# A graph network kernel on one core: the prologue's loads reordered over two queues, the chunk bases spread by a matrix product, the node encoder written out in double-buffered batches

## The chip, the cores and the metric

The kernel runs on one core of one Trainium2 chip. The core has TensorE (PE; its weight loads are listed apart as PEld), VectorE (DVE), ScalarE (ACT), GpSimd (POOL) and SyncE (SP), and 16 DMA engines that serve all queues. Time is the device time of one execution, in microseconds (us), the median of several runs.

## The reference

Two graph networks over 3125 nodes and 103125 edges, sorted by receiver (`dst`). The first has width 64 and two message steps; the second (SAGE) has two layers.

```python
n = _ln(_mlp(node_feat, node_enc_w0, ...))      # node encoder: 16 -> 64 -> 64, layer norm
e = _ln(_mlp(edge_feat, edge_enc_w0, ...))      # edge encoder: 8 -> 64 -> 64
for s in range(2):
    ce = concatenate([e, n[senders], n[receivers]])
    e = e + _ln(_mlp(ce, edge_blk_w0[s], ...))
    agg = segment_sum(e, receivers)
    n = n + _ln(_mlp(concatenate([n, agg]), node_blk_w0[s], ...))
x = _layernorm(x + _mlp(n, dec_w0, ...))
x = _layernorm(x + sage_2(relu(sage_1(x))))
```

`_mlp` is silu(x w0 + b0) w1 + b1, `_ln` a layer norm over the 64 features.

## The kernel before, in words

Edges are worked in 101 chunks (`NCH`) of 1024, nodes in 7 blocks (`NB`) of 512, each block 4 tiles (`J`) of 128 nodes; the last block holds 53 real nodes. The engines run their own programs and meet at semaphores. The program is: a prologue, `node_phase(0)` (the node encoder), edge phase 0, `node_phase(1)`, edge phase 1, `node_phase(2)` with the decoder, two SAGE phases, and a last round. Nothing of edge phase 0 starts before the node encoder's tables are in DRAM, since its senders' rows are gathered from there (POOL, L555).

The prologue: SP issues six loads (L372 to L376): `dst_rows` and `dst_next` (101 rows of 4 KB each), `dst_em` (128 rows), all weights in one tile `packed` (128 rows, 1035 KB), and the node features twice (`x_fm`, 16 rows; `x_em`). DVE and ACT wait for all six on one semaphore (L1079, L584). DVE finds each half chunk's lowest receiver (`base_f`, its *base*) and the widths that decide between a windowed and a general edge phase (the *flag*), sends both through DRAM (L378, L380, L384 to L386) to have them as a row and on all partitions, centres the weights, makes small bias tables, and folds some weights (`folded`, L1122), for which PE makes three small products (L741, L742). Only then does the node encoder start.

`node_phase(0)` is a loop over blocks with one buffer for each stage: ACT copies the block's features (L593); PE does the first product (L749); ACT silu (L606); PE the bias row and the second product (L761, L764); ACT squares (L612); DVE the variance (L1196), a reciprocal root of 11 dependent small instructions (L1158 to L1163) and the scaling (`node_z`, L1199); PE transposes (L772); DVE writes the block's nodes twice (L1212); PE makes the two tables of the first message step (L780); ACT copies them out to `tabn` (L619); DVE cuts the receivers' table into three bf16 parts (`split_tables`, L1172 to L1189); SP stores three tensors a block (L402 to L406). ACT's L619 waits until a block's stores have landed, as `tabn` and `partn` exist once.

## Time and profile before

| | |
|---|---|
| median of 3 timed runs | 2930.33 us (2929.45 to 2930.36) |
| span of the profiled execution, first to last instruction | 2910.9 us |
| profiled execution's own device time | not recorded apart; the median is 19.4 us over the span |
| mean granted TensorE clock over the span | 0.858 |
| PE, DVE, POOL, ACT busy | 80%, 61%, 56%, 22% |
| first matmul of edge phase 0 (L852) | at 153.81 us |
| first gather of edge phase 0 (L555) | at 155.10 us |

Times in the rows count from the span's start. A row of the timeline merges instructions of one line that follow each other; a row of the windows adds up busy time in a stretch. The granted clock is 1.00 at 2.4 GHz and 0.50 at 1.2 GHz.

### The profile page before, as it was taken

The numbers are of one execution on the slowest core, as the hardware profiler recorded it, in microseconds if no ns is written. First come the engines' busy times: TensorE is split into PE (matmuls) and PEld (weight loads), VectorE is DVE, ScalarE is ACT, GpSimd is POOL, SyncE is SP. The second block draws the span as 40 slices with busy tenths as digits, with TensorE's granted clock in tenths as the row PEclk, the third lists the DMA queues.
The fourth block names the chain that finished last, engine by engine and source line by source line (L and its number), as shares of the span: only waits on it lengthen the run. The fifth ranks groups of instructions, "written<-read, shape, count | busy, mean of one in ns | idle before, by whom it ended". The sixth has DMA issues, their size and how long they took to land.

```text
span 2910.9 us, 64107 instructions
## 1 busy us (share of the span) xinstructions
PE 2332.9 (80%) x18493; PEld 1475.0 (51%) x18493; DVE 1783.9 (61%) x5758; ACT 641.4 (22%) x1051; POOL 1633.3 (56%) x1626
## 2 busy tenths in 40 slices
PE   1679989899989898775877788777877788877786
PEld 0446656565656565543444444444444443367485
DVE  3446666666666666456777777777877774433214
ACT  0123333333333333221222222212222222100100
POOL 1067777777777777307777777777777771000000
PEclk9999999999999999757999988889998886555565
DMA  1133333333333333113443343334433330066371
GB/s 43 38 71 80 79 80 79 80 79 80 80 82 80 83 79 80 47 39 94 96 98 96 94 96 97 93 94 97 98 93 94 92 94 18 3 169 170 83 223 39
DMA packets 264161, 248.29 MB, mean 85 GB/s; under 512 B 147998, under 2 KB 187040, under 8 KB 263956
## 3 DMA queue, kind: packets, MB, share of 16 engines
q1 hardware_dynamic: 212388, 194.52, 22.6%
q0 software_dynamic: 51712, 53.06, 11.8%
q8 instruction: 26, 0.43, 0.1%
q14 instruction: 35, 0.29, 0.0%
HBM read 189.04 MB, written 58.36 MB: 85 GB/s over the span
## 4 chain that ended last, share of the span: by engine, by line
PE 26%; POOL 24%; DMA 21%; issue 15%; DVE 6%; DVEq 3%; SPq 2%; ACT 2%; POOLq 0%; ACTq 0%
POOL edge_space L555 24%; DMA edge_space<-send_tab,idx_ring 12%; DMA idx_ring<-in_src_em 7%; PE ps_pre L901 3%; PE ps_seg L925 3%; PE ps_zt L843 2%; DVEq L1326 2%; PE ps_y L861 2%; PE ps_zt L992 2%; PE ps_pre L882 1%; DMA edge_space<-pairs_dram 1%; PE ps_y L764 1%; PE ps_pre L843 1%; PE ps_pre L889 1%; PE ps_misc L861 1%
## 5 line engine op out<-in xcount | busy, mean ns | idle before, releaser
L555 POOL DMA_INDIRECT edge_space<-send_tab,idx_ring x1616 | 1620.5, 1003 | 777.3 <-issue 480.1
L667 ACT ACTIVATE h_buf<-ps_pre,packed 128x512 f32<-128x512 f32 x303 | 208.2, 687 | 935.0 <-PE ps_pre L901 599.5
L1379 DVE TENSOR_REDUCE var_buf<-sq_buf 128x8 f32<-128x520 f32 x303 | 210.4, 694 | 305.5 <-ACT sq_buf L672 304.9
L882 PE MATMUL ps_pre<-ident,edge_space 128*128 128x128 f32 x808 | 141.1, 301 | 319.4 <-DMA edge_space<-send_tab,idx_ring 318.9
L925 PEld LDWEIGHTS ps_seg<-ohe_ring,edge_space 128*64 128x64 f32 x4848 | 298.9, 149 | 187.8 <-issue 180.9
L925 PE MATMUL ps_seg<-ohe_ring,edge_space 128*64 128x64 f32 x4848 | 342.5, 240 | 0.8 <-DVE agg L1407 0.8
L882 PEld LDWEIGHTS ps_pre<-ident,edge_space 128*128 128x128 f32 x808 | 93.5, 149 | 376.4 <-DMA edge_space<-send_tab,idx_ring 280.7
L901 PE MATMUL ps_pre<-e_ring,packed 128*128 128x512 f32 x404 | 263.2, 737 | 3.0 <-ACT e_ring L678 3.0
L861 PE MATMUL ps_y<-w_bd,h_buf 128*128 128x128 f32 x1624 | 246.1, 297 | 0.0
L992 PE MATMUL ps_zt<-edge_space 128*48 128x38 bf16 x5050 | 199.7, 200 | 42.0 <-DMA edge_space<-pairs_dram 15.5
L861 PEld LDWEIGHTS ps_y<-w_bd,h_buf 128*128 128x128 f32 x1624 | 206.2, 199 | 49.0 <-issue 49.0
L992 PEld LDWEIGHTS ps_zt<-edge_space 128*48 128x48 bf16 x5050 | 192.2, 123 | 49.9 <-issue 44.4
L1319 DVE TENSOR_SCALAR edge_space<-h_buf,now_key 128x950 bf16<-128x950 f16 x404 | 196.2, 493 | 10.2 <-PE ps_zt L843 6.3
L1407 DVE TENSOR_TENSOR agg<-agg,ps_seg 128x76 f32 (+1 forms) x404 | 84.6, 209 | 182.8 <-PE ps_seg L925 107.1
L1319 DVE TENSOR_SCALAR sweep_oh<-h_buf,now_key 128x950 bf16<-128x950 f16 x404 | 188.0, 469 | 0.0
L672 ACT ACTIVATE sq_buf<-ps_y 128x512 f32<-128x512 f32 x203 | 121.2, 597 | 264.7 <-PE ps_y L861 261.0
L1390 DVE SCALAR_TENSOR_TENSOR e_ring<-ps_zt,packed,e_ring 128x512 f32<-128x512 f32 x101 | 75.8, 750 | 116.7 <-PE ps_zt L869 115.4
L1330 DVE TENSOR_TENSOR agg<-agg,ps_zt 48x38 f32 x202 | 37.7, 187 | 165.1 <-PE ps_zt L992 120.0
L1384 DVE TENSOR_TENSOR edge_space<-ps_y,rstd_buf 128x512 f32<-128x512 f32 x203 | 135.5, 688 | 5.2
L1373 DVE TENSOR_TENSOR ohe_ring<-node_iota,rel_em 128x512 f32<-128x512 f32 x202 | 137.7, 682 | 0.0
L852 PE MATMUL ps_pre<-attr_ring,packed 16*128 16x512 f32 x202 | 122.7, 689 | 10.6 <-DMA attr_ring<-in_attr_fm 10.6
L1310 DVE TENSOR_TENSOR e_ring<-node_iota,dst_em 128x1024 bf16<-128x1024 f32 x101 | 122.9, 1217 | 0.0
(193 smaller groups left out, 3165.2 us busy)
## 6 DMA issues: line engine op xcount, KB each, us to landing
edge_space<-pairs_dram SPq DMA_DIRECT2D x202, 237.5 KB, 2.9
relb_ring<-rel_dram SPq DMA_DIRECT2D x202, 228.0 KB
edge_space<-send_tab,idx_ring POOLq DMA_INDIRECT x1616
e_dram<-e_ring SPq DMA_DIRECT2D x101, 256.0 KB
e_ring<-e_dram SPq DMA_DIRECT2D x101, 256.0 KB
pairs_dram<-edge_space SPq DMA_DIRECT2D x101, 237.5 KB
prw_ring<-recv_parts SPq DMA_DIRECT2D x404, 14.2 KB
attr_ring<-in_attr_fm SPq DMA_DIRECT2D x101, 32.0 KB
```

Source lines behind the costliest of these rows:

```text
L555: nc.gpsimd.indirect_dma_start(out=ring[u][:, t, :], out_offset=None, in_=tab, in_offset=bass.IndirectOffsetOnAxis(ap=idx_ring[u][:, t:t + ...
L667: nc.scalar.activation(h_buf[i], ps_pre[i][:, :], ACT.Silu, bias=bias).then_inc(h, 1)
L861: last = mm(y_bank(i, u)[:, j * P:(j + 1) * P], h_buf[i][:, j * P:(j + 1) * P], w1_bd[w][:, :], start=False, stop=j == J - 1)
L882: last = mm(ps_pre[1][:, j * P:(j + 1) * P], ring[u][:, 2 * j:2 * j + 2, :].rearrange("p t d -> p (t d)"), ident[:, :], is_transpose=ring ...
L901: mm(ps_pre[1][:, :], w_e[p][:, :], e[:, :], start=False, stop=True).then_inc(s["blk_pre"], 1)
L925: last = mm(ps_seg[at:at + rows, 2 * hf * WCOLS:(2 * hf + 1) * WCOLS], z, ohe_ring[u][:, t, :], start=j == 0, stop=j == J - 1)
L992: last = mm(ps_zt[u % 2][0:PROWS, 0:WIN], parts_flat[:, hi * PROWS:(hi + 1) * PROWS], pairs_in[u][:, hi * WIN:(hi + 1) * WIN], start=hi == ...
L1310: v.tensor_tensor(lo_oh[q], bc(node_iota[:, 0:P].unsqueeze(1), [P, TILES, P]), bc(lo_em[:, bass.ds(c * TILES, TILES)].unsqueeze(2), [P, TI ...
L1319: ins = v.tensor_scalar(pair_oh[g][:, i, :], pair_iota, now_key[q][:, t:t + 1], None, ALU.is_equal)
L1373: v.tensor_tensor(ohe_ring[u][:, :, :], bc(node_iota[:, 0:WCOLS].unsqueeze(1), [P, TILES, WCOLS]), bc(rel_em[:, bass.ds(c * TILES, TILES)] ...
L1379: v.tensor_reduce(out=var_buf[:, i, :], in_=sq_buf[i][:, :, :], axis=AX.X, op=ALU.add).then_inc(done, 1)
L1384: v.tensor_tensor(z[:, :, :], y_bank(i, u)[:, :].rearrange("p (t d) -> p t d", d=D), bc(rstd_buf[:, i, :].unsqueeze(2), [P, TILES, D]), AL ...
```

## The change

Loads. SP issues `packed`, `dst_rows`, `dst_em`; ACT's queue issues `x_fm`, `dst_next`, `x_em`. The two row tensors are padded from 101 to 112 rows (`NROW`). Each group has its own semaphore, and each reader waits only for what it reads.

Bases. Instead of going through DRAM, the bases are put on a diagonal (`base_diag`) and one matmul with ones spreads them over all partitions; another turns the widest span of each row into a row. Both results lie in `ps_misc`.

Node encoder. `node_phase(0)` is replaced by `encode()` on PE and ACT and `encode(g)` on DVE, written out for batches of two blocks (`BATCHES`) with two buffers for each stage, 25 tiles instead of 28. One reciprocal root serves a batch. ACT instead of DVE writes the nodes. Tables go to `tab_all`, a tile that holds all nodes and lies on `agg2` (whose clearing by POOL moves behind edge phase 0); PE reads `x_fm` and `n_fm` directly. SP stores the senders' table once a batch; the receivers' own table is stored in the general case only. The parts are cut by `split_batch(g)` on DVE behind the whole encoder, in the one buffer `part2`, each batch waiting until the batch before has landed (`kept`). The folding of weights, its three PE products and `ready` come behind that. The preparation's pieces are put between the encoder's batches on DVE.

```diff
+NROW = 16 * -(-NCH // 16)
+TILES_OF = [min(NBLK // P, NT - NBLK // P * b) for b in range(NB)]
+BATCHES = [[b for b in (2 * g, 2 * g + 1) if b < NB] for g in range(-(-NB // 2))]
...
         def _(sp):
-            sp.dma_start(dst_rows_i[:, :], I["dst_rows"]).then_inc(st["loads"], 16)
-            sp.dma_start(dst_next, I["dst_next"]).then_inc(st["loads"], 16)
-            sp.dma_start(dst_em_i, I["dst_em"]).then_inc(st["loads"], 16)
-            for dst, src in ((packed[:, :], I["packed"]), (x_fm[:, :], I["x_fm"]), (x_em[:, :, :], I["x_em"])):
-                sp.dma_start(dst, src).then_inc(st["loads"], 16)
...
+            sp.dma_start(packed[:, :], I["packed"]).then_inc(st["packed_in"], 16)
+            sp.dma_start(dst_rows_i[:, :], I["dst_rows"]).then_inc(st["rows_in"], 16)
+            sp.dma_start(dst_em_i, I["dst_em"]).then_inc(st["later_in"], 16)
...
+            for bs in BATCHES:
+                lo, hi = bs[0] * J, bs[0] * J + sum(TILES_OF[b] for b in bs)
+                sp.wait_ge(ND[0]["evac"], bs[-1] + 1)
+                sp.dma_start(send_tab[0].rearrange("(t p) d -> p t d", p=P)[:, lo:hi, :],
+                             tab_all[:, lo:hi, 0, :]).then_inc(ND[0]["stored"], 16)
             sp.wait_ge(st["flag_ready"], 1)
...
+            def store_parts():
+                for g, bs in enumerate(BATCHES):
+                    lo, n = bs[0] * J, sum(TILES_OF[b] for b in bs)
+                    sp.wait_ge(ND[0]["parts"], g + 1)
+                    sp.dma_start(recv_parts[0].rearrange("(j p t) d -> p j (t d)", p=P, t=PARTS)[:, lo:lo + n, :],
+                                 part2[:, 0:n, :, :].rearrange("p j t d -> p j (t d)")).then_inc(ND[0]["kept"], 16)
...
         def _(act):
-            act.wait_ge(st["loads"], LOADED)
+            act.dma_start(x_fm[:, :], I["x_fm"]).then_inc(st["x_in"], 16)
+            act.dma_start(dst_next, I["dst_next"]).then_inc(st["later_in"], 16)
+            act.dma_start(x_em[:, :, :], I["x_em"]).then_inc(st["later_in"], 16)
+            act.wait_ge(st["packed_in"], 16)
...
+                pe.wait_ge(st["packed_in"], 16)
+                pe.wait_ge(st["x_in"], 16)
+                for g in range(len(BATCHES) + 3):
+                    t_of, n_of, s_of, f_of = (batch(g - d) for d in (3, 2, 1, 0))
+                    for k in range(2):
+                        for b in t_of[k:k + 1]:
+                            tables(b)
+                        for b in n_of[k:k + 1]:
+                            turn_back(b)
+                    if g == 1:
+                        pe.wait_ge(st["prepared"], CENTRED)
+                        pe.wait_ge(st["consts"], 1)
+                    for b in s_of:
+                        second_product(b)
+                    if g == 1:
+                        pe.wait_ge(st["prepared"], DIAG)
+                        mm(ps_misc[:, 0:2 * NROW], ones[0:NROW, :], base_diag[:, :, :].rearrange("c k h -> c (k h)"),
+                           start=True, stop=True).then_inc(st["mm"], 1)
...
+                    for b in f_of:
+                        first_product(b)
+                pe.wait_ge(nd["evac"], NB)
+                pe.wait_ge(st["prepared"], FOLDED)
+                for s in range(2):
+                    mm(ps_misc[D:D + 1, s * D:(s + 1) * D], bet_sum[:, s:s + 1], w_a[s][0:D, :], start=True, stop=True)
+                mm(ps_misc[:, P:P + 1], w_e[1][:, :], bet[1][:, :], start=True, stop=True).then_inc(st["mm"], 1)
...
+            def encode(g):
+                nd = ND[0]
+                bs = BATCHES[g]
+                for k, b in enumerate(bs):
+                    n = TILES_OF[b]
+                    dve.wait_ge(nd["sq"], b + 1)
+                    v.tensor_reduce(out=varn[:, k, 0:n], in_=sqn2[k][:, 0:n, :], axis=AX.X,
+                                    op=ALU.add).then_inc(nd["var"], 1)
...
+            def split_batch(g):
+                nd = ND[0]
+                bs = BATCHES[g]
+                lo, n = bs[0] * J, sum(TILES_OF[b] for b in bs)
+                rows, rest = tab_all[:, lo:lo + n, 1, :], rest2[:, 0:n, :]
+                dve.wait_ge(nd["evac"], bs[-1] + 1)
+                wait(dve, nd["kept"], 16 * g)
+                v.tensor_copy(part2[:, 0:n, 0, :], rows).then_inc(nd["split"], 1)
...
+                v.tensor_copy(part2[:, 0:n, 2, :], rest).then_inc(nd["parts"], 1)
...
-            node_phase(0)
-            dve.wait_ge(st["pool_set"], 4)
+            centre_weights()
+            find_bases()
+            encode(0)
+            relative_rows()
+            keep_bases()
+            find_spans()
+            encode(1)
+            find_runs()
+            edge_weights()
+            encode(2)
+            decide()
+            encode(3)
+            for g in range(len(BATCHES)):
+                split_batch(g)
+            fold_weights()
+            keep_folded()
+            dve.wait_ge(st["pool_set"], 3)
+            dve.wait_ge(st["later_in"], 48)
+            v.nop().then_inc(st["ready"], 1)
+            general = dve.value_load(flag[0:1, 0:1], min_val=0, max_val=1)
             either(0)
```

PE's program from its start, before: the folded weights' products, then the blocks; `ps_pre`, `ps_y`, `ps_zt` are the results of first product, second product and transposes or tables.

```order
L741 MATMUL ps_misc<-packed,bet_sum 1x64 x2
L742 MATMUL ps_misc<-packed 128x1
L749 MATMUL ps_pre<-x_blk,packed 64x512
L761 MATMUL ps_y<-nb_row,ones 128x256
L764 MATMUL ps_y<-packed,hn 128x64 x4
L749 MATMUL ps_pre<-x_blk,packed 64x512
L772 MATMUL ps_zt<-ident,zn 64x128 x4
```

The same place after, up to the second batch's first products.

```order
L816 MATMUL ps_pre<-h_fm,packed 64x512 x2
L824 MATMUL ps_y<-packed,ones 128x256
L826 MATMUL ps_y<-packed,hn 128x64 x4
L824 MATMUL ps_y<-packed,ones 128x256
L826 MATMUL ps_y<-packed,hn 128x64 x4
L864 MATMUL ps_misc<-base_diag,ones 128x224
L816 MATMUL ps_pre<-h_fm,packed 64x512 x2
L835 MATMUL ps_zt<-ident,zn 64x128 x4
L835 MATMUL ps_seg<-ident,zn 64x128 x4
```

The three folding products have left the start, each stage comes for two blocks together, and the bases' product stands between second and first products.

DVE's program after, from the encoder's last scaling (L1330) to the folded weights; `part` and `rest` are `part2` and `rest2`, `agg` is `tab_all`. The five rows L1340 to L1348 stand here for the last batch; they come three times before it with 128x8x64.

```order
L1330 TENSOR_TENSOR zn<-ps_y,rstdn 128x64
L1340 CAST part<-agg 128x8x64
L1342 TENSOR_TENSOR rest<-agg,part 128x512
L1344 CAST part<-rest 128x8x64
L1346 TENSOR_TENSOR rest<-rest,part 128x512
L1348 CAST part<-rest 128x8x64
L1340 CAST part<-agg 128x8x64
```

Before, these five stood inside each block's round; now all of them stand between the last scaling and the folding (L1282 to L1292), and nothing of edge phase 0 may start until the folding is done.

## Rows read from the trace of the kernel before

**Rows 1.** The page's head: span, and busy time, share and instructions of each engine.

```profile
span 2910.9 us, 64107 instructions
PE 2332.9 (80%) x18493; PEld 1475.0 (51%) x18493; DVE 1783.9 (61%) x5758; ACT 641.4 (22%) x1051; POOL 1633.3 (56%) x1626
```

**Rows 2.** Chain that ended last, first 160 us: start, us, what.

```profile
24.17 19.29 DMA x_em<-in_x_em
...
55.20 8.94 DMA base_all<-base_dram
...
134.22 2.82 DMA recv_parts<-partn
...
140.84 4.23 DMA recv_parts<-partn
...
150.89 2.87 DMA attr_ring<-in_attr_fm
```

**Rows 3.** Windows of the loads; the last three columns: granted clock, DMA share, GB/s.

```profile
14.00:16.00 2.00, 0.00 (x0) 0.00 (x0) 0.00 (x0) 0.00 (x0) 0.00 (x0) 1.00 0.07 27
24.00:26.00 2.00, 0.00 (x0) 0.00 (x0) 0.00 (x0) 0.00 (x0) 0.00 (x0) 1.00 0.83 314
```

**Rows 4.** Preparation: window 40 to 60 (PE, PEld, DVE, ACT, POOL busy), then two timeline rows.

```profile
40.00:60.00 20.00, 0.25 (x3) 0.28 (x4) 15.12 (x30) 1.91 (x2) 0.00 (x0) 1.00 0.07 15
...
44.28 1.22 DVE L1082 TENSOR_REDUCE base_f<-sweep_oh 101x2 f32<-101x1024 f32 x1
...
65.14 1.19 DVE L1132 TENSOR_TENSOR rel_em<-dst_em,base_all 128x404 f32<-128x404 f32 x2
```

**Rows 5.** Timeline of one round of the node encoder: start, us, engine, line, operation.

```profile
106.94 1.96 PE L749 MATMUL ps_pre<-x_blk,packed 16*64 16x512 f32 x2
107.11 0.38 ACT L612 ACTIVATE sqn<-ps_y 128x256 f32<-128x256 f32 x1 [8.82 <-PE ps_y L764]
107.39 0.59 ACT L619 ACTIVATE tabn<-ps_zt 128x512 f32<-128x512 f32 x1
108.02 0.29 DVE L1172 CAST partn<-tabn 128x256 bf16<-128x256 f32 x1 [5.22 <-ACT tabn L619]
108.34 0.42 DVE L1176 TENSOR_TENSOR restn<-tabn,partn 128x256 f32<-128x256 f32 x1
...
108.94 0.68 ACT L606 ACTIVATE hn<-ps_pre,packed 64x512 f32<-64x512 f32 x1 [0.96 <-PE ps_pre L749]
...
111.24 0.40 DVE L1196 TENSOR_REDUCE varn<-sqn 128x4 f32<-128x260 f32 x1
...
111.46 2.04 PE L780 MATMUL ps_zt<-packed,n_blk 64*128 64x128 f32 x8 [2.56 <-DVE n_fm L1212]
111.68 0.17 DVE L1158 TENSOR_SCALAR newton_i<-varn 128x4 int32<-128x4 int32 x1
...
113.86 0.42 DVE L1199 TENSOR_TENSOR zn<-ps_y,rstdn 128x256 f32<-128x256 f32 x1
...
114.42 1.03 PE L772 MATMUL ps_zt<-ident,zn 128*64 128x128 f32 x4 [0.92 <-DVE zn L1199]
...
115.39 1.22 PE L761 MATMUL ps_y<-nb_row,ones 1*128 1x256 f32 x2
...
116.54 1.97 PE L764 MATMUL ps_y<-packed,hn 64*128 64x64 f32 x8
```

**Rows 6.** Timeline: POOL's clearing of three tiles, and edge phase 0's first matmul.

```profile
4.50 9.12 POOL L536 MEMSET agg<- 128x3584 f32 x3
...
153.81 2.07 PE L852 MATMUL ps_pre<-attr_ring,packed 16*128 16x512 f32 x2 [10.62 <-DMA attr_ring<-in_attr_fm]
```

**Rows 7.** Windows of edge phase 0 and node phase 1, and one timeline row of the latter.

```profile
500.00:600.00 100.00, 88.68 (x746) 58.62 (x744) 66.26 (x199) 32.36 (x50) 74.94 (x77) 1.00 0.33 81
1220.00:1240.00 20.00, 17.86 (x36) 7.33 (x36) 6.72 (x29) 6.71 (x12) 0.00 (x0) 0.50 0.07 21
...
1226.81 1.97 PE L764 MATMUL ps_y<-packed,hn 64*128 64x64 f32 x8
```

More of the change, by code:

```diff
@@ L291, in build @@
                                sums + "in0 in1 in2 in3")[p]) for p in range(4)]
-        edges_done = [sem(f"edges_done{p}") for p in range(4)]
+        edges_done = sem("edges_done")
         mlp = sems("mlp", "block_in pre h y sq var newton z zt n tab evac parts")
-        ND = [{**(mlp if i < 3 else {}), "first": NB * i if i < 3 else 0, **sems(f"n{i}", own)}
-              for i, own in enumerate(("split stored", "scaled split stored", "scaled blk own x1 x1t stored",
+        ND = [{**(mlp if i < 3 else {}), "first": NB * i if i < 3 else 0, "late": NB * max(i - 1, 0), **sems(f"n{i}", own)}
+              for i, own in enumerate(("newton split parts stored kept",
+                                       "scaled split stored", "scaled blk own x1 x1t stored",
                                        "aggd pre h tab x1 stored", "aggd parts newton2 own x1"))]
@@ L362, in counts_in, with batch, ps_zt_of @@
             return s[f"in{u}"], 4 * (c - u) + 16
+        CENTRED, DIAG, SPANS, FOLDED = 1, 2, 3, 4
+        BASES, SPANS_TURNED, BETAS = 1, 2, 3
+        def batch(g):
+            return BATCHES[g] if 0 <= g < len(BATCHES) else []
+        def ps_zt_of(b):
+            return (ps_zt[0], ps_seg)[b % 2]
         BANKS = [(0, HI0 * WIN), (HI0 * WIN, PAIRS)]
@@ L576, in either @@
                 pool.nop()
-            for p in range(4):
+            either(0)
+            pool.wait_ge(ND[0]["kept"], 16 * len(BATCHES))
+            pool.wait_ge(edges_done, 1)
+            nc.gpsimd.memset(agg2[:, :], 0.0).then_inc(st["pool_set"], 1)
+            for p in (1, 2, 3):
                 either(p)
@@ L640, in body @@
                         squares(i, b, q)
-                    if older is not None and i < 2:
+                    if older is not None and i == 1:
                         tables(i, older)
@@ L816, in body @@
                         decoder_second(last)
-                    if older is not None and i < 2:
+                    if older is not None and i == 1:
                         tables(i, older)
@@ L1005, in either @@
                 pe.nop()
-            node_phase(0)
+            encode()
             pe.wait_ge(st["flag_ready"], 1)
@@ L1095, in _ @@
-            link(v.tensor_reduce(out=span_f[:, 5:6], in_=rises[:, 0:CHUNK - RUN], axis=AX.X, op=ALU.max))
-            link(v.tensor_scalar(span_f[:, 4:5], span_f[:, 4:5], float(WIN), None, ALU.mult))
-            v.tensor_scalar(span_f[:, 5:6], span_f[:, 5:6], 1.0, float(WIN), ALU.add,
-                            ALU.mult).then_inc(st["base_ready"], 1)
-            for h in range(2):
-                last = v.tensor_scalar(rel_rows[:, h, :], dst_rows[:, h, :], base_f[:, h:h + 1], None, ALU.subtract)
@@ new lines, in find_bases @@
+            def find_bases():
+                dve.wait_ge(st["rows_in"], 16)
+                link(v.tensor_copy(dst_rows[:, :, :].rearrange("c h e -> c (h e)"), dst_rows_i[:, :]))
+                link(v.tensor_reduce(out=base_f[:, :], in_=dst_rows[:, :, :], axis=AX.X, op=ALU.min))
+                dve.wait_ge(st["ident"], 2)
+                for h in range(2):
+                    last = v.tensor_scalar(base_diag[:, :, h], ident[0:NROW, 0:NROW], base_f[:, h:h + 1], None, ALU.mult)
+                last.then_inc(st["prepared"], 1)
@@ new lines, in relative_rows, with find_spans @@
+            def relative_rows():
+                for h in range(2):
+                    last = v.tensor_scalar(rel_rows[:, h, :], dst_rows[:, h, :], base_f[:, h:h + 1], None, ALU.subtract)
+                last.then_inc(st["rel_ready"], 1)
+            def find_spans():
+                link(v.tensor_reduce(out=top_f[:, :], in_=dst_rows[:, :, :], axis=AX.X, op=ALU.max))
+                link(v.tensor_tensor(span_f[:, 0:2], top_f[:, :], base_f[:, :], ALU.subtract))
+                link(v.tensor_tensor(span_f[:, 2:3], top_f[:, 1:2], base_f[:, 0:1], ALU.subtract))
+                link(v.tensor_tensor(span_f[:, 3:4], base_f[:, 0:1], base_f[:, 1:2], ALU.subtract))
+                v.tensor_scalar(span_f[:, 3:4], span_f[:, 3:4], float(WIN), None, ALU.mult)
+                dve.wait_ge(st["later_in"], 48)
+                link(v.tensor_tensor(rises[:, 0:CHUNK - 1], dst_next[:, 0:CHUNK - 1], dst_next[:, 1:CHUNK], ALU.subtract))
+                link(v.tensor_reduce(out=span_f[:, 4:5], in_=rises[:, 0:CHUNK - 1], axis=AX.X, op=ALU.max))
+                link(v.tensor_scalar(span_f[:, 4:5], span_f[:, 4:5], float(WIN), None, ALU.mult))
@@ L1252, in body @@
                     old, older, last = (near(b, d) for d in (-1, -2, -3))
-                    split = split_tables(i, older) if older is not None and i < 2 else []
+                    split = split_tables(i, older) if older is not None and i == 1 else []
                     decoded = i == 2 and last is not None
@@ L1257, in body @@
                     if decoded:
-                        dve.wait_ge(nd["parts"], nd["first"] + last + 1)
+                        dve.wait_ge(nd["parts"], nd["late"] + last + 1)
                         residual_variance(nd, last, ps_misc[:, 0:J * D_NODE].rearrange("p (j d) -> p j d", d=D_NODE),
```

341 lines of the change are left out of this document (209 added, 132 removed).

## The prediction

> **What bounds the kernel now.** I read the page's head first [rows 1]: the span is 2910.9 us and the timed median 2930.33, so 19.4 us lie outside the span, and I take them as unchanged. No engine is busy in the whole of it, because the program is a string of phases that don't overlap. What the prologue is worth is therefore read from its own end and not from any engine's share: everything up to the first matmul of edge phase 0, at 153.81 us [rows 6], is paid in full, and nothing of the edge phase runs beside it.
>
> Second, the chain that ended last over these 160 us [rows 2]: DVE and ACT stand until the last of six loads lands, at 43.46 (24.17 + 19.29); then comes a stretch of DVE preparation with 8.94 us of waiting for a broadcast from DRAM; then seven rounds of the encoder, the last two held by stores (4.23 us); at the end 2.87 us for the first edge features.
>
> Third, windows say why the loads are slow [rows 3]. From 14 to 16 the core moves 27 GB/s at a DMA share of 0.07, about one engine of sixteen; from 24 to 26 it moves 314 GB/s at 0.83. The slow stretches are the two tensors of 101 rows, the fast one those of 128 and 16 rows.
>
> Fourth, one round of the encoder [rows 5], from the first product at 106.94 to the next one after the second product of 116.54 (which ends at 118.5): 11.5 us, of which PE works 8. The rest is a dependency: PE waits for DVE, which does split, nodes, variance, root (111.68 to 113.86, 2.18 us) and scaling in one row.
>
> **The change part by part.** I rebuild the prologue's timetable from these prices, and compare when the first matmul of edge phase 0 starts.
>
> *Loads.* They come to 2.78 MB (1035 + 2 x 448 + 404 + 2 x 224 KB). Starting at about 2 us and moving 250 (my choice, below the 314 of rows 3) GB/s they end near 13. `packed` shares the engines with the other queue; if the two queues take turns, about 1.93 MB have moved when it is complete, so it lands near 10. `dst_rows` follows at about 12.5. Bounds: `packed` at 7 (alone on its engines at 314) and at 13 (last of all).
>
> This needs 112 rows to spread over the engines, which no row shows: 101 rows run at 27 GB/s, 128 rows at up to 314. I take it that they spread. If not, two tensors of 448 KB need 33 us at 27 GB/s; `dst_rows` is then complete no earlier than 19 us and, taking turns with `dst_next`, near 35. Since DVE's `find_bases` stands ahead of `encode(0)`, that would push the encoder by up to 17 us. The Trainium skill (page "DMA: Bandwidth & Descriptors", section on why a DMA increments its semaphore by 16) says that a copy runs on the largest number of engines up to 16 that divides its slowest dimension on both sides, so 1 for 101 rows and 16 for 112. The 0.07 share of rows 3 agrees for 101; by this rule the 17 us are not paid.
>
> *PE in the encoder.* By the distances between starts [rows 5], four tiles cost 0.97 for the transposes (114.42 to 115.39), 1.15 for the bias row, 1.9 for the second product, 1.96 for the first and 2.04 for the tables: 8.0 us, 2.0 a tile. 25 tiles give 50 us, the two new products about 1.5 (a 256-column one takes 1.22). PE starts at 10 with the first products.
>
> The order is a pipeline of seven steps: tables and transposes of older batches, second products, first products. I walk through it with DVE: `centre_weights` to 12.2, `find_bases` (0.7 for the cast, 1.22 for the reduction as in rows 4, two small ones) to 15. First products of batch 0 to 13.9, second products 14 to 20, the bases' product to 21, first products of batch 1 to 24.8. DVE's `encode(0)` ends 4.0 us behind the second products (squares 0.38, variance 0.40, root 2.18, two scalings of 0.42, handovers): 24.0. So PE, busy to 24.8, doesn't wait. Step 2: transposes to 26.8, second products to 32.9, first to 36.7. DVE puts `relative_rows`, `keep_bases` and `find_spans` into this, 8 us to 32, a little before the squares of block 3, so these are hidden; `encode(1)` is done at 36.9, PE needs it at 38.7. Step 3 (tables and transposes of two blocks 6.0, second 6.1, one small product, a one-tile first product) to 49.8. `find_runs` and `edge_weights` (5 us) lie beside it. Step 4: tables to 51.8, then PE waits 0.5 for `encode(2)` at 52.3, and is done at 57. Step 5: tables of block 4 to 59.1, a wait of 1 for `encode(3)` (60.0), transpose, tables of block 5 to 62.4. Step 6: 0.6 for ACT to free `ps_zt[1]` (L619's 0.59), last tables to 63.5, copied out at 63.7.
>
> So the preparation that cost DVE 15.12 busy microseconds between 40 and 60 [rows 4], and more with L1132 behind that, is almost wholly covered by PE's work. If PE were faster, that cover would go (rival below). The broadcast's 8.94 us are gone; its replacement is 1 us of PE.
>
> *Behind the encoder.* This is where the change adds a row of waits. `split_batch` takes five instructions of 512 elements: 0.29 and 0.42 for 256 elements [rows 5], with 0.17 of it fixed as in the small L1158, make 0.41 and 0.67 for 512; three casts, two subtractions and the handovers are 2.9 us. The first runs 60.0 to 62.9. But SP stores parts only behind the last senders' store (63.7) and the flag: issue at 65.0. A store of 192 KB took 2.82 and 4.23 us with its issue [rows 2]; 192 KB more at 250 GB/s add 0.8, so 3.6 (bounds 2.8 and 5.5). DVE's next split waits for that landing, as `part2` exists once, and the folding is queued behind it. Landed 68.6; split to 71.5, landed 75.2; split to 78.1, landed 81.8; the last split (one tile, 1.0) to 82.8. Folding 1.1, three PE products 1.15, keeping the results 0.8: `ready` at 86. SP's `attrs` waits for `ready`, its issue and landing cost 2.87 [rows 2]: first edge matmul at 89.
>
> *Sum.* 153.8 - 89 = 65 us saved, 2930.3 - 65 = 2865. POOL's clearing of `agg2` (9.12 us for three tiles [rows 6], so 3) moves into node phase 1, where POOL waits for the next tables anyway; if that cover were gone it would cost 3. The broadcast operand in place of `nb1_row` in the later node phases keeps the matmul's columns; I cost it at nothing, at worst 0.3 us in each of 14 rounds, 4 us. Gathers wait for the senders' stores (about 66) and for their indices, which SP issues behind `ready`; they start a little after the first edge matmul, as before.
>
> **The rivals.**
>
> *The encoder runs at full clock.* Before, the durations in the encoder (L764 1.97) equal those in node phase 1 (1.97 at a granted clock of 0.50) [rows 5, 7], so I read the prologue as 1.2 GHz, though its windows print 1.00. With PE dense from 10 to 57 the clock might rise to 2.4. Then PE's 50 us become about 29 and DVE sets the pace: 15.0 for the bases, `encode(0)` to about 20, 8 of preparation, 4 for `encode(1)`, 5 of preparation, 4 and 3 for the last two, so 44 instead of 60. The full 16 us need the high clock from the start; I take 15 and get 2850. Against it: node phase 1 has PE busy for 17.86 of 20 us with the same shapes, and 0.50 all the same [rows 7]. The Trainium skill ("TensorE: Matmul & The Clock Gate", "What's actually happening") says that activity releases the throttle; by that rule this rival would hold, and rows 7 speak against it for these narrow products.
>
> *The loads stay narrow.* 17 us less gain, 2882, by the price above.
>
> *The tail is longer.* Each of three store waits at 5.5 instead of 3.6: 6 us less, 2871. The same direction as a late `packed` (13 instead of 10): 2868.
>
> *Slower than before.* Edge phase 0 begins after another history of PE and could be kept at 1.2 GHz for longer. In full swing it has 88.68 us of PE work in 100 at clock 1.00 [rows 7]; at half the clock that work takes twice as long, so each 100 us of it cost about 89 more. From 72 us' worth of such work at half clock on the whole gain of 65 is lost. Nothing in the trace speaks for this: edge phase 0 has the same shapes and the same idle stretch ahead of it.
>
> *The change does nothing*, because something else sets the first edge matmul. I find no such thing: its releasers all move.
>
> **How the numbers follow.** A measurement of this kernel can tell about 0.2% (6 us) from no change. Forecast, with the low clock and the tail as counted: 0.60, 2859 to 2871, likeliest 2865. Full clock in the encoder: 0.13 (2850). Longer tail or late loads, 2871 to 2876: 0.10. Narrow loads, outside the range: 0.10 (2882). No effect within 6 us: 0.02. Slower: 0.03; the last 0.02 I leave to a gain above 80, which counts as faster. The range 2849 to 2877 takes in these three, 0.83. Faster by over 0.2%: 0.95.
>
> **What would show it.** In the profile after: loads at over 200 GB/s until about 13 and no 27 GB/s stretch; first encoder matmul near 10; PE nearly gapless from 14 to 57 with L826 still 1.97 for eight; DVE's waits in front of L1340 for parts landing, twice or three times about 3 to 4 us; first edge matmul at 85 to 93; every later phase as long as before. Wrong would be: an encoder row at about 1.1 us for L826, a load stretch of one engine, or an edge phase 0 of another length than before.

## The result, and the profile after

| | before | after |
|---|---|---|
| median, us (runs) | 2930.35 (4) | 2865.93 (4) |
| lowest to highest, us | 2929.45 to 2936.53 | 2861.80 to 2866.65 |
| ratio, 95% interval | | 0.9773, 0.9759 to 0.9787 |

The changed kernel is faster by 64.4 us by the medians (62 to 71 by the interval of the ratio); 2865 was predicted. The profiled execution took 2861.8 us with a span of 2859.9. Each engine's share of the span lies within 2 points of [rows 1], so no share says anything of the change here either.

The windows of the loads (the last three columns are granted clock, DMA share and GB/s) answer to [rows 3]:

```profile
2.00:4.00 2.00, 0.00 (x0) 0.00 (x0) 0.04 (x1) 0.00 (x0) 2.00 (x1) 1.00 0.99 164
4.00:6.00 2.00, 0.00 (x0) 0.00 (x0) 0.00 (x0) 0.00 (x0) 2.00 (x2) 1.00 0.79 190
6.00:8.00 2.00, 0.00 (x0) 0.00 (x0) 0.00 (x0) 0.00 (x0) 2.00 (x2) 1.00 1.02 351
8.00:10.00 2.00, 0.94 (x2) 0.34 (x3) 0.93 (x1) 0.00 (x0) 2.00 (x1) 1.00 1.02 271
10.00:12.00 2.00, 2.00 (x4) 0.39 (x2) 1.55 (x3) 0.91 (x1) 0.60 (x1) 1.00 1.03 281
12.00:14.00 2.00, 1.48 (x3) 0.50 (x2) 1.80 (x2) 1.63 (x3) 0.00 (x0) 1.00 0.28 109
```

The 27 GB/s stretches are gone, and the last of the data moves between 12 and 14, where the loads ended at 43.46 before [rows 2]. The timeline shows the start of the encoder (start, us, engine, line, operation; in brackets the idle time before it and what ended it):

```profile
9.06 3.64 PE L816 MATMUL ps_pre<-h_fm,packed 16*64 16x512 f32 x4 [9.06 <-DMA packed<-in_packed]
...
11.09 1.28 ACT L663 ACT_TABLE_LOAD   x1 [11.09 <-PE ps_pre L816]
12.16 0.69 DVE L1221 CAST sweep_oh<-sweep_oh 112x1024 f32<-112x1024 int32 x1 [0.54 <-DMA sweep_oh<-in_dst_rows]
...
13.21 1.19 PE L824 MATMUL ps_y<-packed,ones 1*128 1x256 f32 x2 [0.52 <-ACT hn L663]
...
14.33 1.97 PE L826 MATMUL ps_y<-packed,hn 64*128 64x64 f32 x8
...
22.46 0.76 DVE L1330 TENSOR_TENSOR zn<-ps_y,rstdn 128x256 f32<-128x256 f32 x2
...
23.91 0.42 PE L835 MATMUL ps_zt<-ident,zn 128*64 128x128 f32 x1
```

L826 takes the 1.97 for eight that its predecessor took [rows 5]. Two windows show the encoder, where DVE's preparation stood alone between 40 and 60 before [rows 4]:

```profile
20.00:40.00 20.00, 20.00 (x57) 11.14 (x56) 17.65 (x54) 6.42 (x10) 0.00 (x0) 1.00 0.00 0
40.00:60.00 20.00, 18.25 (x69) 13.27 (x68) 7.01 (x34) 6.09 (x12) 0.00 (x0) 1.00 0.15 39
```

PE works 20.00 of 20 us, with DVE busy for 17.65 beside it (its part of the encoder and the preparation). That the preparation is covered is tested by `prep_first` below. Then the tail, again from the timeline (SPq is SP's DMA queue; its row runs from the first of the four issues to the end of the last):

```profile
51.19 1.06 PE L835 MATMUL ps_zt<-ident,zn 128*64 128x128 f32 x4 [0.52 <-DVE zn L1330]
...
59.52 0.42 PE L835 MATMUL ps_zt<-ident,zn 128*64 128x128 f32 x1 [1.23 <-DVE zn L1330]
...
63.52 0.28 ACT L683 ACTIVATE agg<-ps_zt 128x128 f32<-128x128 f32 x1 [0.94 <-PE ps_zt L844]
65.03 16.39 SPq L412 DMA_DIRECT2D recv_parts<-part  x4
68.22 0.43 DVE L1340 CAST part<-agg 128x512 bf16<-128x512 f32 x1 [6.04 <-DMA recv_parts<-part]
...
74.04 0.43 DVE L1340 CAST part<-agg 128x512 bf16<-128x512 f32 x1 [3.02 <-DMA recv_parts<-part]
...
79.87 0.20 DVE L1340 CAST part<-agg 128x64 bf16<-128x64 f32 x1 [3.04 <-DMA recv_parts<-part]
...
83.89 0.82 SPq L470 DMA_DIRECT2D attr_ring<-in_attr_fm  x2
...
87.47 2.07 PE L982 MATMUL ps_pre<-attr_ring,packed 16*128 16x512 f32 x2 [4.40 <-DMA attr_ring<-in_attr_fm]
```

The last row answers to the one at 153.81 [rows 6]: edge phase 0 begins 66.3 us earlier. Two rows of the kernel before, the encoder's first product and its last copy of tables, divide these 66.3 us:

```profile
60.78 1.96 PE L749 MATMUL ps_pre<-x_blk,packed 16*64 16x512 f32 x2
...
145.10 0.60 ACT L619 ACTIVATE tabn<-ps_zt 128x512 f32<-128x512 f32 x1 [7.44 <-DMA recv_parts<-partn]
```

The encoder begins at 9.06 instead of 60.78, 51.7 us earlier. It takes 54.7 us (9.06 to 63.80) instead of 84.9 (60.78 to 145.70), 30.2 less. What stands between it and the first edge matmul takes 23.7 us instead of 8.1, 15.6 more, as the splits and the folded weights now lie there. In the chain that ended last, the landings of three stores of parts take the place of the two in [rows 2]:

```profile
65.03 3.09 DMA recv_parts<-part
71.05 2.90 DMA recv_parts<-part
76.87 2.92 DMA recv_parts<-part
```

One number does not fit at first sight. The prologue is shorter by 66.3 us and the medians by 64.4, but the two profiled spans differ only by 51.0 (2910.9 to 2859.9). The next section begins with that.

### The profile page after: what moved, and what is told of

The parts are those of the page before. It is cut to its first block, busy times and chain, and to the rows that moved or that the text cites. A ratio compares the mean times of both kernels' runs of the same rounds, so it can differ in the third digit from the quotient of the medians.

```text
span 2859.9 us, 63948 instructions
## 1 busy us (share of the span) xinstructions
PE 2336.7 (82%) x18482; PEld 1480.5 (52%) x18482; DVE 1774.8 (62%) x5701; ACT 641.6 (22%) x1050; POOL 1647.2 (58%) x1626
## 4 chain that ended last, share of the span: by engine, by line
PE 26%; POOL 25%; DMA 21%; issue 16%; DVE 5%; DVEq 4%; ACT 1%; SPq 1%; POOLq 0%; ACTq 0%
POOL edge_space L580 25%; DMA edge_space<-send_tab,idx_ring 12%; DMA idx_ring<-in_src_em 7%; PE ps_pre L1031 3%; PE ps_seg L1055 3%; DVEq L1506 3%; PE ps_zt L973 2%; PE ps_zt L1122 2%; PE ps_pre L1012 1%; PE ps_y L991 1%; PE ps_pre L973 1%; PE ps_y L973 1%; PE ps_misc L991 1%; PE ps_y L894 1%; PE ps_pre L1019 1%
## 5 line engine op out<-in xcount | busy, mean ns | idle before, releaser
L1122 PE MATMUL ps_zt<-edge_space 128*48 128x38 bf16 x5050 | 205.2, 202 | 38.0 <-DVE agg L1510 13.3
L1122 PEld LDWEIGHTS ps_zt<-edge_space 128*48 128x48 bf16 x5050 | 197.9, 125 | 45.7 <-issue 38.6
```

The lines of the kernel that those rows point to most:

```text
L1122: last = mm(ps_zt[u % 2][0:PROWS, 0:WIN], parts_flat[:, hi * PROWS:(hi + 1) * PROWS], pairs_in[u][:, hi * WIN:(hi + 1) * WIN], start=hi == ...
```

## The experiments

The kernels ran in three groups, each on a chip of its own with the kernel before beside them: `before_again` to `parts_each`; `prep_first` to `tail_early`; and the last three. So times are compared as ratios to the kernel before, or within a group. The changed kernel itself was run again only in the third group, and the ratios of four or five runs are uncertain by 0.2 to 0.3%, 6 to 10 us; effects of a few us are therefore read from the start of the first edge matmul in the profiled execution: 153.8 before, 87.5 after (88.7 in `after_again`).

**The kernel before, unchanged** (`before_again`).

> The kernel before, unchanged, to see its span beside its time. Theory A (of the prediction): 19.4 us lie outside the span, so a run of 2930 us has a span near 2911. Theory B: about 2 us lie outside, as in the runs of the changed kernel (2861.8 with a span of 2859.9), and the execution profiled before was some 17 us shorter than the timed ones; then spans lie 2 us under the times, and the spread sits in one phase, edge phase 1 by the comparison of the two traces (from its first pair count to the first SAGE product 1207.8 us before, 1219.5 after). A gives span 2911, B gives 2925 to 2930 in most runs.

Measured: 2923.29 us (10 runs, 2914.46 to 2927.42), ratio 0.9999 (0.9984 to 1.0013). Its profiled execution had a span of 2912.6 and took 2914.46: 1.9 us lie outside the span, not 19.4. The same kernel spreads over 13 us in these ten runs and over 18.6 in the thirteen beside them, and both its profiled executions lie at the lower end. The spread is behind the prologue. To see where, I take the start of the first pair count (L843 before, L973 after) and of the first SAGE product (L992, L1122):

| profiled execution | first edge matmul | first pair count | first SAGE product | between the last two |
|---|---|---|---|---|
| before | 153.8 | 1353.9 | 2561.6 | 1207.7 |
| `before_again` | 153.7 | 1348.9 | 2562.2 | 1213.3 |
| after | 87.5 | 1288.4 | 2507.8 | 1219.4 |
| `after_again` | 88.7 | 1288.5 | 2506.9 | 1218.4 |

So the short profiled execution of before hid 12 us of the gain in its pair-counting stretch. `warm_start`, `dram_bases` and `prep_first` below took 1219.4, 1215.4 and 1216.9 there, `wide_rows_only`, whose later code is that of before, 1219.2, and `tail_early_again`, with the new prologue, 1211.9. Long and short stretches occur with either prologue, so I read it as spread.

The medians say the same without any one execution. Take from each median the start of the first edge matmul and the 1.9 us outside the span; what is left is everything behind the prologue:

| chip | left, us |
|---|---|
| first result | before 2774.7, after 2776.5 |
| first group | `before_again` 2767.7, `wide_rows_only` 2767.8, `narrow_rows` 2768.7, `parts_each` 2770.2 |
| second group | `prep_first` 2758.6, `dram_bases` 2758.6, `warm_start` 2759.4, `tail_early` 2757.9 |
| third group | `after_again` 2767.5, `tail_early_again` 2770.6, `tail_warm` 2767.5 |

On one chip it agrees within 3.1 us, whatever the prologue; between the chips it differs by 19. So the prologue's gain arrives whole within these few us, and times in us from two chips must not be subtracted.

**The padding of the rows alone** (`wide_rows_only`, on the kernel before) and **everything else without it** (`narrow_rows`, on the changed kernel).

```diff
+NROW = 16 * -(-NCH // 16)
-        dst_next = words[0:NCH, 0:CHUNK].bitcast(i32)
+        dst_next = words[0:NROW, 0:CHUNK].bitcast(i32)
...
-    a["dst_rows"] = np.concatenate([dst, np.repeat(dst[-1:], pad)]).reshape(NCH, CHUNK)
+    a["dst_rows"] = np.concatenate([dst, np.repeat(dst[-1:], over)]).reshape(NROW, CHUNK)
```

and for `narrow_rows`:

```diff
-NROW = 16 * -(-NCH // 16)
+NROW = NCH
```

> The kernel before with one part of the change: the tensors of 101 rows (two loads, and the store of relative rows) are padded to 112 rows; order, queue and semaphore stay. Theory: 101 rows run on one DMA engine at 27 GB/s and 112 rows on sixteen; 2.8 MB then end near 13 us and not at 43.5, and the 8.94 us wait for the broadcast of bases, queued behind the store of relative rows, shrinks to about 2.5. Gain 30 us for the loads, 30 to 33 in all: 2897 to 2900. Rival: the gain came from the order and the second queue; then the loads still end near 40 and the time stays above 2925.

> The changed kernel with the row tensors at 101 rows again; new order, two queues and own semaphores stay. By the price in the prediction: the two loads take turns on one engine, the receivers' rows are complete near 35 us instead of 12, DVE's bases stand ahead of the encoder's first root, so about 17 us slower than the changed kernel, 2883; the first matmul still near 9 us. Rival: the new order hides a slow load anyway, because only bases and flag need it: within 5 us of 2866.

The padding takes in three transfers: the loads of `dst_rows` and `dst_next`, and the later store of the relative rows (`rel_rows`).

Measured: `wide_rows_only` 2891.77 us (4 runs), ratio 0.9886 (0.9861 to 0.9911), first edge matmul at 122.1, 31.7 earlier. `narrow_rows` 2881.86 (4 runs), ratio 0.9867 (0.9833 to 0.99), first edge matmul at 111.25, 23.8 later than with the padding. So of the 66.3 us the padding is worth 31.7 when it is put in alone and 23.8 when it is put in last, a half to a third; the rest alone is worth 42.6. The two sum to 8 us more than they give together, as the new order already hides part of a slow load. No run takes the batches of the encoder alone. The chain of `wide_rows_only` has, in place of the 19.29 up to 43.46:

```profile
3.09 9.29 DMA x_em<-in_x_em
```

In `narrow_rows` the chain, and the issue of the third load on SP's queue, read:

```profile
1.19 39.29 DMA sweep_oh<-in_dst_rows
...
1.56 13.14 SPq L392 DMA_DIRECT2D agg_blk<-in_dst_em  x1
```

and its windows and waits (waiting engine and line, what it waits for, us in total, times, longest):

```profile
24.00:26.00 2.00, 0.00 (x0) 0.00 (x0) 0.00 (x0) 0.00 (x0) 0.00 (x0) 1.00 0.07 27
...
PE ps_misc L864 <- DVE base_diag L1225: 24.3, 1, 24.3
```

With 101 rows a stretch runs at 27 GB/s as in [rows 3]; with 112, in the changed kernel, no such stretch is left, and the loads together move up to 351. The rival of narrow loads had the right mechanism but too low a price: `dst_rows` landed at 40.5, not near 35, and PE stood for 24.3 us at the bases' product, against the 17 forecast.

**The wait for the one `part2`** (`parts_each`): every batch's parts get a place of their own, in slots of `edge_space` that the encoder doesn't use. DVE then waits once, for all stores, behind `ready`.

```diff
...
-                wait(dve, nd["kept"], 16 * g)
-                v.tensor_copy(part2[:, 0:n, 0, :], rows).then_inc(nd["split"], 1)
+                v.tensor_copy(part_all[:, lo:lo + n, 0, :], rows).then_inc(nd["split"], 1)
...
+            dve.wait_ge(ND[0]["kept"], 16 * len(BATCHES))
```

> The changed kernel with a place of its own for each batch's bf16 parts, so that DVE's split of a batch no longer waits for the store of the batch before (6.04, 3.02 and 3.04 us in the changed kernel's trace); a wait for all stores stands ahead of edge phase 0. Theory: these 12 us are on the path that sets the end; ready comes near 72 instead of 83.8, first edge matmul near 75.5 instead of 87.47, time 2854. Rival: the stores then pile up on one queue and the first edge loads stand behind them, so that 4 us or less are gained: 2862.

Measured: 2847.68 us (4 runs), ratio 0.9732 (0.9706 to 0.9758) against 0.9773 for the changed kernel, which is 12 us. First edge matmul at 75.6, 11.9 earlier than in the changed kernel. The timeline has no landing between two splits, and the stores leave in one go:

```profile
64.87 0.42 DVE L1341 CAST edge_space<-agg 128x512 bf16<-128x512 f32 x1
65.10 4.01 SPq L414 DMA_DIRECT2D recv_parts<-edge_space  x4
...
75.62 1.22 PE L984 MATMUL ps_pre<-attr_ring,packed 16*128 16x512 f32 x1 [4.86 <-DMA attr_ring<-in_attr_fm]
```

The 12.1 us of DVE's waits (6.04 + 3.02 + 3.04) in the changed kernel were thus paid almost in full (11.9), as the prediction had them.

**DVE's preparation ahead of the first encoder batch** (`prep_first`). This takes the cover away: `relative_rows`, `find_spans`, `find_runs`, `edge_weights` and `keep_bases` stand before `encode(0)`.

```diff
+            relative_rows()
+            find_spans()
+            find_runs()
+            edge_weights()
+            keep_bases()
             encode(0)
-            relative_rows()
-            keep_bases()
-            find_spans()
             encode(1)
-            find_runs()
-            edge_weights()
             encode(2)
```

> The changed kernel with DVE's preparation (relative rows, spans, runs, edge weights, keeping the bases) moved ahead of the encoder's first root, instead of between the batches. Theory: between the batches it lies beside PE's work and costs nothing; in front it is paid: from 15 us on, DVE has 13 us of it, so the first scaling is done near 36 instead of 23 us and PE waits about 11 us once. First edge matmul near 99 instead of 87.5, time 11 us over the changed kernel's. Rival: the batches speed up by what was taken out from between them, because DVE paced the encoder: 3 us or less slower.

Measured: 2855.06 us (4 runs), ratio 0.9805 (0.978 to 0.9831), 6 to 7 us above `dram_bases` and `warm_start` on the same chip; first edge matmul at 94.6, 7.1 later than in the changed kernel, where 11 was expected. The row that pays:

```profile
30.63 1.06 PE L835 MATMUL ps_zt<-ident,zn 128*64 128x128 f32 x4 [6.48 <-DVE zn L1330]
```

The preparation in front is 12.8 us of DVE (14.30 to 27.11), but it fills 4.75 us in which DVE waited for the first squares in the changed kernel (2.14 and 2.61 before L1322), and PE there was itself busy until 23.91, some time after its first scaled block was ready. So the first transposes came 6.7 us later (23.91 to 30.63), not 11. The preparation between the batches is covered, and 7 us of its 12.8 come back when the cover goes.

**The bases through DRAM again** (`dram_bases`), with the new order kept: base_f to DRAM, a broadcast back, no product of PE.

```diff
+            sp.wait_ge(st["prepared"], DIAG)
+            sp.dma_start(base_dram, base_f[0:NCH, :]).then_inc(st["sent"], 16)
+            sp.wait_ge(st["sent"], 16)
+            sp.dma_start(base_all[:, :, :].rearrange("p c h -> p (c h)"),
+                         base_dram.rearrange("(a c) h -> a (c h)", a=1).to_broadcast([P, NCH * 2])
...
-                dve.wait_ge(st["mm"], BASES)
+                dve.wait_ge(st["sent"], 32)
```

> The changed kernel with the bases spread through DRAM as before (one store, a wait, one broadcast load), without the diagonal and its matmul; the spans still turn by a matmul. Theory: a store and a load of this size take about 2.3 us each with nothing in the queue, so the bases lie on all partitions near 20 us, before DVE asks for them at 23.9; PE saves its 1.0 us product. So the matrix product by itself is worth nothing: within 2 us of the changed kernel, first edge matmul 86.5 to 87.5. Rival: the way through DRAM costs its 9 us wait of before again: 5 to 9 us slower.

Measured: 2847.93 us (4 runs), ratio 0.9781 (0.9749 to 0.9813) against 0.9773; first edge matmul at 87.4. The timeline:

```profile
18.42 0.34 SPq L396 DMA_DIRECT2D base_all<-base_dram  x1
...
24.57 0.25 DVE L1252 CAST base_i<-base_all 1x202 int32<-1x202 f32 x1
```

DVE comes to the bases at 24.57 and waits for nothing, so the matrix product is worth nothing beside the other changes. But the new order is not what hid the broadcast. In the kernel before, the 8.94 us [rows 2] are the way from issue to landing and not DVE's wait: DVE worked on and stood for 2.69 us. In `wide_rows_only`, with the old order and the same way through DRAM, it doesn't stand at all. First the row of before, then that of `wide_rows_only`:

```profile
64.24 0.58 DVE L1129 CAST dst_em<-agg_blk 128x808 f32<-128x808 int32 x1 [2.69 <-DMA base_all<-base_dram]
...
31.51 0.58 DVE L1130 CAST dst_em<-agg_blk 128x808 f32<-128x808 int32 x1
```

So the padding took this wait away. That it did so by widening the store of `rel_rows`, which SP issues ahead of the broadcast, is likely but not tested by itself.

**PE warmed before the first product** (`warm_start`): 16 products of 128x128 into an unused bank, while the loads run.

```diff
+                pe.wait_ge(st["consts"], 1)
+                for _ in range(16):
+                    mm(ps_seg[:, 0:P], ones[:, :], ones[:, :], start=True, stop=True)
```

> The changed kernel with 16 dummy products of 128x128 f32 on PE while it waits for the loads (2 to 9 us), into a PSUM bank that the encoder writes later; nothing of the result changes. Theory: wide products raise the granted clock, but the encoder's own narrow ones (16, 64 or 1 rows, 64 columns) do not hold it, as in node phase 1 (0.50 at 90% busy): after a few us the eight L826 products are back at 1.97 us and at most 5 us are gained. Rival: any dense work holds the clock; the eight products stay near 1.1 us, PE stops being the pace, first edge matmul near 72 to 77, 10 to 15 us faster. Third: the clock does not rise in 7 us at all, no difference.

Measured: 2848.58 us (4 runs), ratio 0.9772 (0.9745 to 0.9799), first edge matmul at 87.3: no gain. The timeline and windows (granted clock third from the end):

```profile
2.19 6.41 PE L850 MATMUL ps_seg<-ones 128*128 128x128 f32 x32 [2.19 <-DVE ones L1212]
9.16 1.93 PE L816 MATMUL ps_pre<-h_fm,packed 16*64 16x512 f32 x4 [0.56 <-DMA packed<-in_packed]
12.46 1.19 PE L824 MATMUL ps_y<-packed,ones 1*128 1x256 f32 x2 [1.37 <-ACT hn L663]
...
11.00:12.00 1.00, 0.09 (x1) 0.00 (x0) 0.63 (x2) 0.99 (x2) 0.00 (x0) 0.53 0.96 293
...
20.00:40.00 20.00, 20.00 (x58) 11.36 (x57) 17.47 (x52) 6.63 (x11) 0.00 (x0) 0.50 0.01 1
```

The first products took 1.93 instead of 3.64, so they ran at full clock. The clock then fell close to where these products ended at 11.09 and PE began to stand for 1.37 us, while ACT loaded its table (0.53 is the mean over the microsecond from 11 to 12); it stayed at 0.50 with PE busy for 20.00 of 20 us. This run also shows, from records, what the durations in the prediction only suggested: the encoder runs at 1.2 GHz. What it doesn't show is whether the clock fell because of the shapes of the first products, or would have fallen with any work there.

**The rest of the tail** (`tail_early`, from `parts_each`): the folded weights and the first split go into DVE's gap before `encode(3)`, and `ready` ahead of the last small split.

```diff
+            fold_weights()
+            split_batch(0)
             encode(3)
-            for g in range(len(BATCHES)):
-                split_batch(g)
-            fold_weights()
+            split_batch(1)
+            split_batch(2)
...
             v.nop().then_inc(st["ready"], 1)
+            split_batch(3)
```

> The kernel with a place for each batch's parts, and in addition the folding of weights and the first split moved into DVE's idle time ahead of the last batch, and ready given before the last small split. Theory: ready came at 72 there; folding, the PE products and one split (1.0 + 1.2 + 0.8 + 2.9 us, less what now waits for PE) leave the path: first edge matmul near 71.3 instead of 75.6, 4 us faster than that kernel and 16 faster than the changed one. Rival: SP, which stores four batches of parts before it issues the first edge loads, sets the start instead: 2 us or less.

Measured: 2833.31 us (4 runs), ratio 0.9727 (0.9702 to 0.9753), first edge matmul at 73.5: 2.1 us before `parts_each` instead of 4 (the ratios don't tell the two apart). SP is the late one now, not DVE: the last folded weight is kept at 66.6, while SP issues stores until 69.3:

```profile
65.55 3.78 SPq L414 DMA_DIRECT2D recv_parts<-edge_space  x4
...
66.47 0.15 DVE L1294 TENSOR_TENSOR packed<-packed,ps_misc 128x1 f32<-128x1 f32 x1
...
69.90 1.52 SPq L472 DMA_DIRECT2D attr_ring<-in_attr_fm  x2
...
73.53 2.07 PE L984 MATMUL ps_pre<-attr_ring,packed 16*128 16x512 f32 x2 [8.08 <-DMA attr_ring<-in_attr_fm]
```

**The changed kernel and the best version side by side, and one with a warm PE at the end** (`after_again`, `tail_early_again`, `tail_warm`; 5 runs each). `tail_warm` adds to `tail_early`, behind the last products of the folding:

```diff
                 mm(ps_misc[:, P:P + 1], w_e[1][:, :], bet[1][:, :], start=True, stop=True).then_inc(st["mm"], 1)
+                for _ in range(26):
+                    mm(ps_seg[:, 0:P], ones[:, :], ones[:, :], start=True, stop=True)
```

> The changed kernel again, nothing edited, beside the two that follow on one chip. If its gain is the shorter prologue and nothing else, the time is 64 to 66 us below the kernel before, its first edge matmul is at 87.5 and the edge and node work behind it takes what it takes in the kernel before, up to the spread of runs of some 13 us. If the 1219 us that edge phase 1 took in its first profile is lasting (12 us more than in the first profile of before), the stretch from the first pair count to the first SAGE product is near 1219 again, and the gain is nearer 55.

> The kernel tail_early again, nothing edited: an own place for each batch's parts, and the folded weights and the first split ahead of encode(3). First edge matmul at 73.5, 14.0 us ahead of the changed kernel; by the theory that the start of the edge work alone sets the end, its time lies 14 us below that of the changed kernel on the same chip (ratio to it 0.995). The rival is that edge phases drift and give part of it back: then the difference is 5 us or less.

> tail_early with 26 products of 128x128 into an unused place of PSUM, issued by TensorE between the folded weights (64.9) and the first edge matmul (73.5), where it stood idle. If the wide products raise the granted clock within 7 us, as at the start of warm_start, and the edge phase holds it, the first edge products take about half (2.07 for two of them becomes 1.1) and what ran at the low clock up to about 95 gains 3 to 6 us. If the edge phase's start waits for gathers and for VectorE and not for TensorE, it gains nothing: same time within 1 us, only the rows are shorter.

| | median, us | lowest to highest | ratio to before (95%) | first edge matmul | first gather |
|---|---|---|---|---|---|
| before (9 runs) | 2924.70 | 2914.32 to 2935.66 | | | |
| `after_again` | 2858.09 | 2852.13 to 2863.16 | 0.9773 (0.9749 to 0.9796) | 88.7 | 89.5 |
| `tail_early_again` | 2845.11 | 2839.52 to 2850.78 | 0.9737 (0.9716 to 0.9758) | 72.6 | 74.7 |
| `tail_warm` | 2845.07 | 2841.43 to 2848.37 | 0.973 (0.9708 to 0.9751) | 75.7 | 75.1 |

`after_again` repeats the gain with 66.6 us. `tail_early_again` is 13.0 us under the changed kernel on the same chip, where the first edge matmuls lie 16.1 apart and the first gathers 14.8. `tail_warm` gains nothing. Its rows:

```profile
65.30 7.69 PE L880 MATMUL ps_seg<-ones 128*128 128x128 f32 x52
...
75.12 1.10 POOL L582 DMA_INDIRECT edge_space<-send_tab,idx_ring  x1 [64.53 <-DMA idx_ring<-in_src_em]
...
75.66 2.07 PE L986 MATMUL ps_pre<-attr_ring,packed 16*128 16x512 f32 x2 [2.67 <-issue]
...
65.00:67.00 2.00, 2.00 (x10) 1.00 0.43 106
...
69.00:71.00 2.00, 2.00 (x20) 1.00 1.02 263
...
75.00:76.00 1.00, 0.34 (x1) 0.79 0.32 78
76.00:80.00 4.00, 3.22 (x7) 0.50 0.22 42
```

The windows here are of PE alone (busy, clock, DMA share, GB/s). The dummies speed up on the way, from 10 rows in 2 us to 20, so the clock did rise; but behind an idle stretch of 2.67 us it falls, within the microsecond from 75 to 76 (mean 0.79), and the first edge products take 2.07 as ever. Whether edge work that really began at full clock would save anything was therefore not tested. Why the first product stood 2 to 3 us later than in `tail_early` and `tail_early_again`, with the idle time put down to issue, stays open.

That lateness leaves no mark in the time: the medians are equal, though five runs that spread over 7 to 11 us can't exclude a cost of 3. In the profiles it shrinks quickly: the first of the edge phase's first products came 3.1 us later than in `tail_early_again` (75.66 and 72.59), the third only 1.4 (90.14 and 88.76), and POOL's first gather only 0.4. So the first edge matmul is a marker of where edge phase 0 starts. It serves as long as the gathers move with it, and in every other run they begin 0.6 to 2.1 us behind it; that it is paid in full by itself is not shown.

## Why the prediction was right, and where not

Loads: `packed` was there at 9.06 (forecast 10), `dst_rows` at 12.16 (12.5), and the five windows from 2 to 12 average 251 GB/s, where 250 was taken. That 112 rows spread over the engines was an assumption, with a price of 17 us; `narrow_rows` shows that it was needed, and that its price is 23.8. The rival's step failed on the arrival of `dst_rows` (40.5 for 35), although it priced two tensors of 448 KB where with 101 rows they have 404.

Encoder: `encode(0)` was ready at 23.2 (24.0), the transposes of step 4 waited 0.52 (0.5) for `encode(2)`, `encode(3)` waited 1.23 (1) and the last tables began at 62.72 (end 63.5, and 63.48 measured). PE at 2 us a tile was right because the clock stayed low: `warm_start` has the record for it. One thing was not in the sum: ACT loads its table for 1.28 us at 11.09, ahead of the first silu; it made PE wait 0.52 and delayed the second products. That the loads came early covered it, which the sum had no claim to.

Tail: SP issues at 65.03 (65.0); the landings took 3.09, 2.90 and 2.92 against 3.6 each. This term was too large by 1.9 us in all; it is most of why the first edge matmul came at 87.47 and not 89. `parts_each` shows that these waits were on the path.

The broadcast: the prediction reads the 8.94 us as waiting. That was wrong: DVE stood for 2.69 of them, and none with the padding alone. The replacement by a product of PE, which it counts as a gain, was worth nothing (`dram_bases`). The time was built up from the new timetable, where this gain is no term, so the number did not suffer.

The start of edge phase 0: that everything up to its first matmul "is paid in full" is more than the runs show, since in `tail_warm` it slipped by 3 us, the gathers did not, and no loss is seen. Between before and after, matmul and gathers moved together (by 66.3 and 66.8 us), so this too left the number alone.

Outside the span: "19.4 us lie outside the span" was wrong. It is 1.9 to 2.1 us in every run but one (2.5), and the profiled execution was simply a short one. The sum took its difference off the median, so the number did not suffer, but the same mistake read the other way (spans compared: 51 us) would have said that a quarter of the gain was lost.

That 2865.93 lies within 1 us of 2865 is luck: the timetable was 1.5 us off at its end, and the gain itself is known to some 4 us only.

Rivals: full clock in the encoder is excluded by L826 at 1.97 for eight, narrow loads and a longer tail by the rows above. Slower: from first edge matmul to first pair count it took 1200.9 and 1199.8 us after, 1200.1 and 1195.2 before, and by the medians what lies behind the prologue is as long as it was, within 2 us; nothing of size was given back there. The Trainium skill (page "TensorE: Matmul & The Clock Gate", section "What's actually happening") says that activity releases the throttle. This kernel's traces agree for the 128x128 dummies, after which the next products ran at full clock (1.93 instead of 3.64 us), and disagree for the encoder's products, which stayed at 0.50 while PE was busy for 20.00 of 20 us, both in `warm_start`.

## What to carry to other kernels

Look first for a load whose row count keeps it on one DMA engine (here a DMA share of 0.07 and 27 GB/s): padding 101 rows to 112 was a third to a half of the gain, for a few lines. Before replacing a slow transfer, look whether anyone stands for it: the broadcast took 8.94 us to land, but DVE stood for 2.69 of them, and for none once the rows were padded. Hide preparation behind the engine that sets the pace; and when stages are packed, check each single buffer at the seam, as `part2` alone held back 11.9 us. Compare medians of timed runs on one chip and take from profiles only where a stretch begins and ends: a profiled execution can be one of the shortest of its kernel, and here two spans made 51.0 us of a gain of 64.4.

## What the runs showed of the hardware

- A narrow load also holds up the queue behind it: in `narrow_rows`, with `dst_rows` moving in a stretch of 27 GB/s at a DMA share of 0.07, the issue of the next load took 13.14 us, where the two issues ahead of it took 0.39 and 0.31. In `wide_rows_only` all six issues took 0.41 to 0.44.
- PE's busy share alone doesn't tell the clock: in `warm_start` PE was busy for 20.00 of 20 us at 0.50, with products 1, 16 and 64 partitions deep and transposes of 128, while edge phase 0 has 88.68 of 100 at 1.00 [rows 7]. The mix of shapes differs between the two, but no run isolates it as the reason.
- A raised clock was lost twice: in the microsecond in which the encoder's first products ended and PE began to stand (`warm_start`, 11 to 12), and in the one in which an idle stretch of 2.67 us behind the dummies ended (`tail_warm`, 75 to 76). It was still 1.00 behind the 0.56 us between dummies and first products (`warm_start`, 1.93 instead of 3.64).
- The windows print 1.00 for the clock where the execution has no clock record yet: the changed kernel's encoder shows 1.00 and the 1.97 us rows of 0.50. Durations decide in such a stretch.
